# Three maximum jobs spread over the last key block and its end, semaphore waits moved to later rounds, a load of reciprocals moved up in its queue, and an inversion moved behind two tiles

## The edit

- The amid-block jobs of the last key block are given as 14 after the sixth matmul, 15 after the eighth and 16 after the tenth; before, 14 and 15 stood as a pair after the fourth.
- VectorE reduces job 17, and joins the second half's maxima, as its first work in stage B, no longer as its last in stage A.
- TensorE waits for the cleared output bank at round 3 of unit 0 and for the ones rows of the third pack at round 12; before, for both at round 2.
- In the unit with two still to come (unit 13) SyncE issues the load of the reciprocals ahead of the next unit's first-half maxima rows; before, behind them.
- In stage C the inversion of the second batch row's sums comes behind the sums of tiles 0 and 1 on VectorE, no longer ahead of all, and VectorE's loop over the chunks is unrolled.

```diff
--- before.py
+++ after.py
@@ -784,7 +784,9 @@
                                              op1=ALU.subtract).then_inc(qk_cut.sem, 1)
                     if last:
                         for n in FIRST_AT[j]:
-                            take(FIRST[n], n, place_of(n), 0)
+
+                            if n < NF - 1:
+                                take(FIRST[n], n, place_of(n), 0)
                     if not last and j < CT:
                         dve.wait_ge(*x_loaded[j][i + 1])
                         norm(0, i + 1, j, x_in[:, j, :])
@@ -1079,7 +1081,7 @@
 
 
 
-FIRST_AMID = [{}, {}, {}, {6: (6,)}, {}, {}, {}, {4: (14, 15), 10: (16,)}]
+FIRST_AMID = [{}, {}, {}, {6: (6,)}, {}, {}, {}, {6: (14,), 8: (15,), 10: (16,)}]
 FIRST_BEHIND = [(0, 1), (2, 3), (4, 5), (7,), (8, 9), (10, 11), (12, 13), (17,)]
 FIRST_AT = [FIRST_BEHIND[j] + (sum(FIRST_AMID[j + 1].values(), ()) if j + 1 < len(FIRST_AMID) else ())
             for j in range(len(FIRST_BEHIND))]
@@ -1339,6 +1341,9 @@
                     sp.dma_start(w_out_raw[:, :, :], woT.rearrange("(c p) d -> p c d", p=P)).then_inc(w_loaded.sem, 16)
                 if not first:
                     store(u - 1, 1)
+                if left == WEIGHTS_LEFT:
+                    sp.wait_ge(*r_out[0])
+                    load_reciprocals(sp, 0, 0, r_scr, r_in, o_loaded)
                 if left == 0:
                     sp.wait_ge(*o_scaled[CT - 1])
                     load_reciprocals(sp, 0, 1, r_scr, r_in, o_loaded)
@@ -1352,9 +1357,6 @@
                     store_reciprocals(sp, 0, sums, r_scr, s_turned, r_out)
                     load_results(sp, 0, 0, o_scr, o_in, o_loaded)
                     load_rows_of(sp, 0, x1_scr, x1_in, x1_loaded)
-                if left == WEIGHTS_LEFT:
-                    sp.wait_ge(*r_out[0])
-                    load_reciprocals(sp, 0, 0, r_scr, r_in, o_loaded)
                 store(u, 0)
                 if left == 0:
                     sp.wait_ge(*c_turned[CT - 1])
@@ -1473,8 +1475,9 @@
 
         @block.vector
         def _(dve):
+            take = maxima_taker(dve, ps, tops)
+            take(FIRST[NF - 1], NF - 1, place_of(NF - 1), 0)
             dve.memset(ps[:, O_BANK, :], 0.0).then_inc(o_clear.sem, 1)
-            take = maxima_taker(dve, ps, tops)
 
             def result_lo(t, chunk=0):
                 dve.wait_ge(*o_hi[chunk * CT + t])
@@ -1678,8 +1681,9 @@
                 if not last:
                     pe.wait_ge(*loaded[nr][ni - (nr == 0)])
                 for k in range(ROUNDS):
-                    if first and k == 2:
+                    if first and k == 3:
                         pe.wait_ge(*o_clear[0])
+                    if first and k == 12:
                         pe.wait_ge(*ones_in[2][0])
                     if k in BESIDE and not last:
                         round_of(u, r, k, BESIDE[k])
@@ -1852,7 +1856,7 @@
                 dve.tensor_scalar(x_n[:, t, :], x2[:, t, :], moments[:, t, 0:1], rstd[:, t:t + 1],
                                   ALU.subtract, ALU.mult).then_inc(norm_ok.sem, 1)
 
-            def chunk(i, last):
+            def chunk(i, first, last):
                 for g in range(GC):
                     dve.wait_ge(*a_hi[i * GC + g])
                     group_a_lo(dve, a_fac, a_all, g, (i + 1) * GC + g, a_cut.sem)
@@ -1861,6 +1865,8 @@
                     proj_sum(i, t)
                     if t:
                         norm_out(i, t - 1)
+                    if first and t == 1:
+                        turn_sums(dve, 1, sums, s_loaded, s_turned)
                     if t > 1:
                         turn_lo(i, t - 2)
                 norm_out(i, CT - 1)
@@ -1876,10 +1882,8 @@
                     take_ffn(i, t)
                     take_ffn(i, t + 1)
 
-            turn_sums(dve, 1, sums, s_loaded, s_turned)
-            with dve.Fori(0, NC - 1) as i:
-                chunk(i, False)
-            chunk(NC - 1, True)
+            for i in range(NC):
+                chunk(i, i == 0, i == NC - 1)
 
         @block.tensor
         def _(pe):
```

## The program it belongs to

```python
def attn(x, Wq, bq, Wk, bk, Wv, bv, Wo, bo):
    q, k, v = [heads(x @ W.T + b) for W, b in ((Wq, bq), (Wk, bk), (Wv, bv))]
    scores = jnp.einsum('bhqd,bhkd->bhqk', q, k) / math.sqrt(hd)
    scores = jnp.where(causal, scores, -jnp.inf)
    out = jnp.einsum('bhqk,bhkd->bhqd', jax.nn.softmax(scores, axis=-1), v)
    return out.transpose(0, 2, 1, 3).reshape(b, l, d) @ Wo.T + bo

def ffn(x, gate, kernel, bias, lora_A, lora_B, lora_A_shared, lora_B_shared):
    # own adapters picked by gate for each of 8 groups of 256 rows, and a shared pair
    return x @ kernel + bias + own_adapter(x) + shared_adapter(x)

x = x + 0.5 * ffn(layernorm(x))
x = x + attn(layernorm(x))
x = x + 0.5 * ffn(layernorm(x))
```

## The kernel as it stood

| | before |
|---|---|
| median of 3 runs | 817.45 us (812.65 to 818.35) |
| profiled execution | 814.04 us, span 812.3 us |
| PE busy | 753.2 us (93%) |
| PEld busy | 476.3 us (59%) |
| DVE busy | 587.0 us (72%) |
| ACT busy | 419.7 us (52%) |
| POOL busy | 232.1 us (29%) |
| mean granted TensorE clock | 0.973 |

### Profiler output for the unedited kernel

The page is one execution under the profiler, slowest core; times in us unless marked ns, Lnnn a source line. Parts: engine busy times, 40 slices in busy tenths (PEclk is TensorE's granted clock), DMA queues, the critical chain, the costliest instruction groups (busy, mean ns, idle before and its releaser), DMA issues. The chain is left out here.

```text
span 812.3 us, 16803 instructions
## 1 busy us (share of the span) xinstructions
PE 753.2 (93%) x5324; PEld 476.3 (59%) x5324; DVE 587.0 (72%) x848; ACT 419.7 (52%) x849; POOL 232.1 (29%) x436
## 2 busy tenths in 40 slices
PE   4899999999887999999999999999999899979997
PEld 3678888888655445444544455444544445658885
DVE  4768647576476688888888988898898775345763
ACT  2433232142012577877787778777788674422121
POOL 4344223342101023112321232213314522235541
PEclk9999999999996699999999999999999899999999
DMA  9845253351983755676558745775488404326811
GB/s 295 242 136 224 63 198 126 129 192 47 231 190 95 124 69 73 80 103 86 70 69 106 89 72 72 91 102 77 76 145 141 79 10 63 133 68 134 207 52 52
DMA packets 68573, 93.64 MB, mean 115 GB/s; under 512 B 29820, under 2 KB 30332, under 8 KB 68204
## 3 DMA queue, kind: packets, MB, share of 16 engines
q1 hardware_dynamic: 68236, 92.22, 54.5%
q10 hardware_dynamic: 288, 0.79, 0.5%
HBM read 57.48 MB, written 35.39 MB: 114 GB/s over the span
## 5 line engine op out<-in xcount | busy, mean ns | idle before, releaser
L1420 ACT ACTIVATE b_probs<-ps 128x512 f32<-128x512 f32 (+2 forms) x640 | 314.2, 559 | 114.2 <-PE ps L1582 111.7
L1132 DVE TENSOR_REDUCE top<-ps 128x2 f32<-128x1024 f32 (+2 forms) x256 | 228.6, 950 | 22.7 <-PE ps L1176 22.0
L1404 POOL TENSOR_SCALAR_AFFINE_SELECT b_probs<-b_probs 128x256 f32<-128x256 f32 x256 | 101.9, 409 | 357.9 <-ACT b_probs L1420 355.3
L1582 PE MATMUL ps<-early_q_pack,early_k_pack 50*128 50x512 f32 (+3 forms) x528 | 154.0, 414 | 2.4 <-ACT b_probs L1420 2.4
L1176 PE MATMUL ps<-early_k_pack,early_q_pack 48*128 48x512 f32 (+3 forms) x440 | 111.7, 382 | 20.2 <-DVE top L1132 15.2
L1176 PEld LDWEIGHTS ps<-early_k_pack,early_q_pack 48*128 48x128 f32 x440 | 65.3, 196 | 89.0 <-DVE top L1132 59.5
L1598 PE MATMUL ps<-b_probs,v_pack 128*17 128x512 f32 (+3 forms) x1056 | 114.5, 507 | 0.3
L1120 DVE TENSOR_REDUCE top<-ps 128x8 f32<-128x1024 f32 x64 | 77.3, 1223 | 40.1 <-PE ps L1191 40.0
L1582 PEld LDWEIGHTS ps<-early_q_pack,early_k_pack 50*128 50x128 f32 x528 | 73.4, 192 | 45.1 <-ACT b_probs L1420 37.7
L1582 PE MATMUL ps<-b_q_pack,b_k_pack 50*128 50x512 f32 (+3 forms) x240 | 69.9, 405 | 2.4 <-DMA b_q_pack<-neg_scr 2.4
L644 ACT ACTIVATE parts<-ps,a_b_qk 128x512 fp32r<-128x512 f32 x32 | 22.0, 689 | 89.9 <-PE ps L94 44.2
(11 more groups left out here) (176 smaller groups left out, 1206.0 us busy)
## 6 DMA issues: line engine op xcount, KB each, us to landing
early_q_pack<-q_scr SPq DMA_DIRECT2D x66, 128.0 KB, 5.3
q_scr<-parts SPq DMA_DIRECT2D x16, 512.0 KB, 2.8
k_scr<-parts SPq DMA_DIRECT2D x16, 512.0 KB, 2.8
early_k_pack<-k_scr SPq DMA_DIRECT2D x60, 128.0 KB, 5.9
v_scr<-a_v_tile SPq DMA_DIRECT2D x16, 272.0 KB, 2.2
a_x_in<-x SPq DMA_DIRECT2D x16, 256.0 KB, 2.7
x_scr<-a_x_b SPq DMA_DIRECT2D x16, 256.0 KB, 2.1
o_scr<-o_t SPq DMA_DIRECT2D x128, 32.0 KB
```

The lines of the kernel that those rows point to most:

```text
L1132: last = dve.tensor_reduce(kinds(kind, 1, 1)[:, e, :, 0, q], banks[:, :, at:at + w], AX.X, ALU.max)
L1404: pool.affine_select(out=diagonal, in_=diagonal, compare_op=ALU.is_ge, fill=0.0, base=0, pattern=[[0, PAIRS], [1, P]], channel_multiplier= ...
L1420: act.activation(probs[:, s % PBUF, e, pairs[0]:pairs[-1] + 1, 0:w], ps[:, exp_bank(r, j), 0:len(pairs) * w].rearrange("p (r n) -> p r n", ...
L1582: mm = pe.matmul(ps[:, exp_bank(r, j), n * w:(n + 1) * w], k_pack[r][rows_of(e, SROWS), pairs[n], kt * P:(kt + 1) * P], q_pack[r][rows_of( ...
```

## Expected

TensorE, busy 93% of the span, was taken to bound the kernel at all three changed places. Sum: 817.45 - 3.4 - 4.8 + 5 = 814.2, plus 1 us for a longer low clock: 815 us, expected range 806 to 823.

## On the chip

Change in run time: +1.1%.

| | before | changed |
|---|---|---|
| median | 812.65 us (9 runs, 806.99 to 818.35) | 819.31 us (9 runs, 813.89 to 822.51) |
| ratio | | 1.0106, 95% interval 1.0071 to 1.0140 |
| profiled span | 812.3 us | 819.1 us |
| PE busy | 753.2 us | 757.3 us |
| mean granted clock | 0.973 | 0.971 |

The changed kernel is slower by 1.1%, 8.6 us of 812.65 us. The ratios in this text are formed from fast runs alone, without the executions in the slower state, while a median takes all runs, so a ratio is not the quotient of two medians (here these are 6.7 us apart). The three runs of before that stood ahead of the prediction had a median of 817.45 us; the nine now have 812.65 us.

What follows compares the result with a forecast made beforehand.

Steps and rivals of the forecast that it cites:

- the moved load: Start of unit 14: maxima rows queue behind the reciprocals, TensorE waits about 6 to 8 us; net loss 5 us.
- the inversion's gain: Stage C: with two tiles ahead of the inversion, TensorE's 3.23 us idle closes and the low clock behind it goes; 4.8 us.
- the first unit: End of stage A and stage boundary: shorter TensorE idles before jobs 14 and 15 and around job 17; 1.6 + 1.8 = 3.4 us.
- the old wait of 2.4 us at the unit's round 6: Unit 14, round 6: TensorE's existing 2.36 us wait would be hidden by the new wait at the unit's start.
- a net wait of 5 us: Unit 14: loss from the 6 to 8 us start wait, with the 2.36 us wait at round 6 hidden.
- the low clock behind it: After unit 14's start wait: a low clock likely as before; 1 us added to the sum for a longer one.
- the clock would stay high behind the shorter gaps: After the two gaps around the end of stage A: several us more won if so; given less than even odds.

## Looking back

### Why the prediction was wrong: the moved load cost half as much again as I counted, and the inversion's gain came back as a wait

I forecast 815 us, 806 to 823, with gains of 3.4 us at the first unit and 4.8 us in stage C, and a loss of 6 us from the moved load of the reciprocals. Against the 817.45 us of the three runs at hand that was slightly faster; measured it is slower by 1.1% (0.7 to 1.4%), 819.31 against 812.65 us. That 819.31 us lies between 806 and 823 bears out no step: the direction was wrong.

The main cause of the slowdown is the load of the reciprocals (eight DMAs of 128 KB), which SyncE issues ahead of the rows of maxima that the next attention unit, unit 14 of 0 to 15, starts with, in place of behind them. With it alone put back, the rest of the change as it is, the ratio to the kernel before was 0.9991 (0.9947 to 1.0034), and with it alone moved, all else as before, 1.0156 (1.0040 to 1.0272). The first gives 1.15% or 9.3 us for it (5 to 14 us, estimated from the two intervals), the second 1.56% or 12.7 us with a wide interval.

1. The moved load: the mechanism was right, the size was not. I said that the rows would queue behind the reciprocals, that TensorE would wait at the start of unit 14 for 6 to 8 us, and that the old wait of 2.4 us at the unit's round 6 would vanish. TensorE waited 5.5 us in the changed kernel, 4.2 and 6.8 us in two others with the move, and the old wait was gone. What queues is a 16 KB store that must land before the rows can be loaded, which I hadn't named: it was issued 3.8 us later, and the load of the rows followed 9.1 us after it in place of 5.6 us. The step that failed is the term's size: I counted a net wait of 5 us and 1 us for the low clock behind it. The net wait was some 4 us (5.5 us on average, against 1.6 us for the old wait), less than I counted, and about 5 us more came with it. From VectorE's 30th to its 32nd transpose of the negated maxima, which bracket the wait, three kernels with the move took 36.7, 41.6 and 40.2 us, and five without it 31.4, 30.9, 32.7, 28.1 and 28.1 us, in one profiled execution each. The means are 39.5 and 30.2 us, 9.3 us apart, as the first of the two ratios says. I put the 5 us down to the low clock; no run tests the clock by itself. In the kernel with the load alone moved the granted clock was 0.50 from 640 to 655 us and below 1.00 until 665 us. Without the move, the stretch took 28.1 us in both kernels whose clock never fell there (waits of 0.9 and 1.2 us) and 30.9 to 32.7 us in the three in which it fell (waits of 1.4 to 2.4 us). I had seen both the wait and the low clock behind it, and gave the clock 1 us. The Trainium skill, "TensorE: Matmul & The Clock Gate", section "What's actually happening", says that the clock has two levels and that the moment of a change varies from run to run. The 0.50 and 1.00 of these stretches agree with the levels, and it also agrees that the same code at the first unit ran at 0.50 until 280 us in one kernel and was back at 1.00 from 265 us in another.

2. The inversion behind two tiles in stage C: the step failed. I said that the 3.23 us idle ahead of the first transposed tile would close and that the low clock behind it would go, 4.8 us in all. Both happened, and stage C took 93.9 us all the same, against 93.5 us; with the inversion put back it took 93.3 us, and the ratio was 1.0113 against 1.0106. I had counted what waits ahead of the inversion and put at nothing what waits behind it. The inverted sums go to DRAM, come back spread over the partitions, and scale the second chunk; before the change this scaling began 22.5 us after the stage's start, after it 26.1 us, and TensorE idled 3.1 us for the second chunk and then ran at the low clock. With the inversion behind one tile, on the kernel before, the inversion began as early as ever, since VectorE only waited for the sums until then; the scaling stayed at 22.5 us, the first idle was 0.85 us and the second 0.26 us. Stage C took 90.0 us, against 93.3 to 93.5 us in five kernels with the inversion ahead of all tiles, and the kernel was faster, with a ratio of 0.9936 (0.9903 to 0.9968). With the inversion behind two tiles and the reciprocals' load of stage B put back, stage C took 91.6 us with 2.3 us of idle at the second chunk, so the give-back is part or all of the gain, by the execution.

3. The first unit, 3.4 us: I said that spreading the maximum jobs and reducing the last one (job 17) in stage B would shorten two idle stretches. They fell from 2.13 to 0.44 us and from 3.33 to 2.02 us, 3.0 us together. (I had taken 1.5 us off the second one but counted 1.8 us; by my own figures the term was 3.1 us.) At the third round TensorE then idled 1.30 us for the late maxima, where before it had idled 0.91 us for the ones rows. Alone, this part had a ratio of 0.9980 (0.9935 to 1.0025): 1.6 us, not clear of zero. That the clock would stay high behind the shorter gaps I gave less than even odds; it fell at the boundary in all kernels. How long it stayed low differed more among kernels with the same code there than between old and new code: 57.5, 57.5 and 49.5 us from the 1st transpose (last key block) to the 4th (unit 1) with the old code, 52.8, 49.0, 52.8 and 48.5 us with the new.

4. The first 230 us of the profile took 4.6 us longer in the changed kernel: VectorE's 1st transpose stood at 237.0 us, before at 232.3 us, ahead of all changed work. Kernels without the first unit's change had it at 231.2, 232.3 and 236.0 us, the five with a part of it at 235.6 to 237.0 us. A part of the lateness goes with the clock near 30 us of the span, in code that is the same in all eight kernels: TensorE idles 2.1 to 3.1 us there in each, and behind it the granted clock fell in the six late ones (0.50 to 0.76 from 30 to 35 us) and stayed at 1.00 in the two early ones. A row of VectorE that stood at 87.9 and 88.0 us in these two stood at 89.1 to 91.9 us in the six, 90.1 us in the changed kernel. The rest of the changed kernel's 4.6 us falls where its clock was 0.66, from 220 to 230 us. The clock fell there in four of the five kernels with a part of the first unit's change, and in none of the three without it; so I can't exclude that this share belongs to the change. Comparing two profiles without such landmarks would have laid all of it on the changed work.

The sum with the measured sizes: 9.3 us for the load, nothing for the inversion, 1.6 us won at the first unit, 7.7 us in all, beside the measured 8.6 us (5.8 to 11.4). What share of the first unit's 1.6 us is real stays open.

### What to carry to other kernels

A small transfer that the next stage waits for must not be issued behind a large one that nobody needs soon: look up when each DMA of a queue is needed, and add the backlog of transfers to the issue time (here 3.8 us of issue and 3.5 us of transfers). When an operation is moved back so that one consumer need not wait, follow its result to the other consumer, DRAM round trip included, and move it only as far as that one's slack allows; here one tile won 3.5 us of the stage, and two tiles nothing in one execution and 1.9 us in another. A wait on TensorE can cost its own length and then the low clock behind it, which here, by my reading, more than doubled the price of the longest ones.

### What the runs showed of the hardware that I had not expected

- The clock can stay low while TensorE is fully busy: in the kernel before it was 0.50 from 255 to 280 us, with TensorE recorded busy 5.00 of 5.00 us in four of these five stretches. In another kernel with the same instructions there it was back at 1.00 from 265 us.
- Whether a gap lowers the clock isn't decided by its length alone. After an idle of 2.13 us ahead of the same job it fell in the kernel before (0.66 from 245 to 250 us) and stayed at 1.00 in another kernel. Near 29 us of the span, with the same code, it fell after idles of 2.07, 2.40, 2.56, 2.63, 3.09 and 3.11 us and not after 2.63 and 2.92 us. Around unit 14 it fell after waits of 1.4, 2.2, 2.4, 4.2, 5.5 and 6.8 us and not after 0.9 and 1.2 us.
- A 16 KB store issued behind eight loads of 128 KB took 8.2, 9.1 and 9.4 us until the DMA that waited for it could be issued, against 4.9 to 5.8 us at the same place without these loads ahead, and 1.9 us in a quiet queue (641.53 to 643.46 in the changed kernel).
